# Column sums of a softmax: long and short rows of scores in alternation

### Which function is being tuned?

```python
scores = jnp.einsum('bhqd,bhkd->bhqk', q, k) / math.sqrt(d)
...
causal = jnp.where(j <= i, jnp.array(0.0, scores.dtype), neg)
scores = jnp.maximum(scores + causal, neg)
...
tmp_attn = jax.nn.softmax(scores.astype(jnp.float32), axis=-1).astype(scores.dtype)
tmp_sum = jnp.sum(tmp_attn, axis=-2)
_, topk_idx = jax.lax.top_k(tmp_sum, heavy_budget)
```

### Which lines change?

The list `parts`, which all engines follow, takes the rows q in the order 15, 0, 14, 1, ..., 8, 7 and no longer 15, 14, ..., 0. The parts of one row stay together, and nothing else is altered: places in `e`, rounds of column sums and the parts after which they are issued are the same.

```diff
-    parts = [(q, a, min((q + 1) * P - a * PART, PART)) for q in range(NT - 1, -1, -1) for a in range(-(-(q + 1) * P // PART))]
+    turns = [q for r in range(NT // 2) for q in (NT - 1 - r, r)]
+    parts = [(q, a, min((q + 1) * P - a * PART, PART)) for q in turns for a in range(-(-(q + 1) * P // PART))]
```

### What does the profiler show before the change?

How to read it: one execution, slowest core, us unless ns; L and a number is a source line. 1 busy time by engine, 2 the same in 40 slices (tenths; PEclk the granted TensorE clock), 3 DMA queues, 4 the chain that set the end, 5 groups by cost and what they waited for, 6 DMA issues and landing times. The chain is left out here.

```text
span 6855.4 us, 88414 instructions
## 1 busy us (share of the span) xinstructions
PE 5441.6 (79%) x29266; PEld 3952.9 (58%) x29266; DVE 4408.3 (64%) x6083; ACT 2494.9 (36%) x4668; POOL 2466.5 (36%) x2730
## 2 busy tenths in 40 slices
PE   1899968777777777777789989948787067896999
PEld 1688845555555555555557668837333056453887
DVE  3688868777777777777767732226676955673322
ACT  1455534333333333333356521112777000441211
POOL 0000036666666666666423211100000077670111
PEclk6999979888888888888899989969788566897999
DMA  4444442232222322232132110047321043543000
GB/s 133 164 171 163 164 133 62 69 81 69 62 64 70 79 67 63 70 78 69 41 109 86 45 62 19 19 134 257 77 55 38 0 96 93 109 96 126 28 19 34
DMA packets 662029, 578.97 MB, mean 84 GB/s; under 512 B 465952, under 2 KB 559472, under 8 KB 629680
## 3 DMA queue, kind: packets, MB, share of 16 engines
q1 hardware_dynamic: 660128, 572.42, 29.9%
q0 software_dynamic: 1536, 1.69, 0.1%
HBM read 390.19 MB, written 183.82 MB: 84 GB/s over the span
## 5 line engine op out<-in xcount | busy, mean ns | idle before, releaser
L303 PE MATMUL proj_acc<-proj_xn,proj_w 128*128 128x512 f32 x3072 | 698.9, 389 | 6.2 <-ACT proj_decay L369 5.4
L303 PEld LDWEIGHTS proj_acc<-proj_xn,proj_w 128*128 128x128 f32 x3072 | 576.0, 188 | 129.2 <-ACT proj_decay L369 8.4
L1565 POOL TENSOR_TENSOR scan_stage<-scan_X,scan_k 128x384 f32<-128x384 f32 (+3 forms) x448 | 467.2, 1071 | 480.3 <-PE scan_bc_ps L1360 469.4
L946 POOL TENSOR_TENSOR ffn_hid_low<-ffn_hid,ffn_hid_high 128x512 fp32r<-128x512 f32 x128 | 164.8, 1288 | 1092.8 <-ACT ffn_hid_high L936 1092.8
L999 DVE TENSOR_TENSOR ffn_hid<-ffn_gate,ffn_l 128x512 f32<-128x512 f32 x128 | 88.0, 688 | 585.1 <-PE ffn_l L882 352.2
L395 DVE SCALAR_TENSOR_TENSOR proj_y<-proj_raw,proj_cw,proj_y 128x2048 f32<-128x2048 f32 x144 | 338.5, 2351 | 121.6 <-ACT proj_y L344 110.3
L2266 DVE TENSOR_REDUCE csum_peak<-csum_sc 128x1 f32<-128x1024 f32 (+7 forms) x384 | 337.7, 910 | 116.9 <-PE csum_sc L2187 65.4
L882 PE MATMUL ffn_g<-ffn_xn,ffn_w 128*128 128x512 f32 x1536 | 374.1, 393 | 10.4 <-issue 10.4
L1723 DVE TENSOR_REDUCE scan_us<-scan_P 128x64 f32<-128x320 f32 x512 | 365.7, 714 | 17.6
L1360 PE MATMUL scan_bc_ps<-scan_stage,scan_ones 128*128 128x512 f32 x512 | 364.4, 801 | 11.8 <-POOL scan_stage L1565 10.0
L882 PE MATMUL ffn_l<-ffn_xn,ffn_w 128*128 128x512 f32 x1536 | 369.8, 390 | 0.0
(11 more groups left out here) (275 smaller groups left out, 13626.8 us busy)
## 6 DMA issues: line engine op xcount, KB each, us to landing
scan_abar<-decays SPq DMA_DIRECT2D x64, 1024.0 KB, 4.7
csum_qk<-qk SPq DMA_DIRECT2D x96, 256.0 KB
cmax_qk<-qk SPq DMA_DIRECT2D x96, 256.0 KB
attend_qk<-qk SPq DMA_DIRECT2D x96, 256.0 KB
xnT<-ln_xt SPq DMA_DIRECT2D x64, 256.0 KB, 3.8
proj_beta_rows<-beta SPq DMA_DIRECT2D x16, 1024.0 KB, 8.0
stream_k<-proj_y SPq DMA_DIRECT2D x16, 1024.0 KB, 3.9
stream_beta_k<-proj_resb SPq DMA_DIRECT2D x16, 1024.0 KB, 4.0
```

Source lines behind the costliest of these rows:

```text
L303: mm = pe.matmul(acc[:, (j * TT + t) % 8, :], w[:, u, wh, j, k, :], xn[:, xh, k, t * TOK:(t + 1) * TOK], start=(p == 0 and k == 0), stop=( ...
L1565: return pool.tensor_tensor(out, a, b, ALU.mult)
```

### How fast was the old version?

| | |
|---|---|
| time, median of 3 runs | 6848.62 us (6837.99 to 6852.76) |
| the profiled execution's own time | 6857.22 us |
| its span in the trace | 6855.4 us |
| PE, DVE, ACT, POOL busy over the span | 79%, 64%, 36%, 36% |
| mean granted TensorE clock | 0.876 |
| scores of the column sums (L2187) | 4820.9 to 5285.3 us |

### What was expected?

It took sequential turns of 1024-column parts through one buffer to bound the column sums: 26.4 + 1.3 + 2.4 = 30.1 us a head against 29.0, so 16 x 1.1 = 18 us slower, 6865 us, range 6820 to 6905.

### What happened to the run time?

New time over old: 1.0053, so slower.

| | before | after |
|---|---|---|
| median time | 6848.55 us (5 runs, 6837.99 to 6852.76) | 6886.78 us (5 runs, 6876.50 to 6892.89) |
| ratio, 95% interval | | 1.0053 (1.0041 to 1.0065) |
| span of the profiled execution | 6855.4 us | 6890.4 us |
| first score of the phase to the first load of the next phase | 4820.9 to 5302.53: 481.6 us | 4824.0 to 5333.32: 509.3 us |
| a head in the steady state | 29.16 us | 30.73 us |

The change made the kernel slower by 38 us. A head is measured from one copy-out of sums to the next: before (5199.89 - 4879.15) / 11, after (5317.47 - 4887.31) / 14. Before, the heads differ among themselves, from 28.2 to 31.3 us; after, each takes 30.7 or 30.8 us.

What follows compares the result with a forecast made beforehand.

Steps and rivals of the forecast that it cites:

- no order could gain more than 90 us of it: Column sums: ScalarE waits 5.6 us a head for a peak, so 16 x 5.6 = 90 us is all any order could gain.
- A turn of 3.3 us, eight to a head: Column sums: scoring to exponential 2.03 us, exponential 1.11, about 0.15 to next scoring; eight sequential turns make 26.4 us a head.
- The uneven buffers as the reason: Three score buffers: which part follows in which decides; 8,192 columns against 4,608 and 4,608, before 5,760, 5,888 and 5,760.
- What comes on top of eight turns: Each head: 1.3 us more at its end, and about 0.8 us in each of three groups with two rounds, 2.4 us.
- The size, 18 us slower forecast: Column sums: a head takes 30.1 us against 29.0, so 16 x 1.1 = 18 us slower.
- The rival, that an even mix might hold the clock up: TensorE's rounds: a higher clock saves about 0.9 us on two rounds of each head, ending at 6818 us; faster given 0.25.

### Why was the prediction right, and where it was off?

**The main cause.** The phase is bound by how few parts of scores can be on their way at once: three. A 1024-column part needs about 3.3 us from its exponential to that of the next 1024-column part in its buffer (a turn), and two shorter parts give ScalarE only about 1.5 us to do beside its 1.1 us. The new order puts a short row behind every long one, so each of the eight groups of three parts has one such turn, and seven of the eight end in 0.64 us or more of idle ScalarE (over the head's end the copies of the sums fill it); before, the short rows came together at the end of a head and ran there with 0.15 us of waiting in 4.97 us. Number that shows it: with the column sums left out, going from three to four buffers took the new order from 31.10 to 23.36 us a head, 6879.4 to 6751.6 us, and the new order was then no longer slower than the old one (23.85 us a head, 6760.2 us). These runs had the lower clock throughout, where a turn with three buffers takes 3.77 us, and the old order with three buffers was run only with two of the ten rounds of column sums kept: 29.92 us a head against 31.40 us of the new order. That the interleaving and not the head's new start costs the time is shown by two more runs: with row 0 alone moved behind row 15 a head took 27.79 us, and with the start of a head as before and the alternation kept 30.74 us, against 30.73 us with the whole change.

**That idle ScalarE is what to count, and no order could gain more than 90 us of it.** Counting it held: 1.51 of the 1.55 us that a head got longer are idle time of ScalarE, its own work of about 22.4 us a head (29.18 - 6.76) did not change. The ceiling of 90 us was not tested, and it came from the waits for a peak alone: by the idle time counted here, 6.76 us a head, it would be 108 us. The best order that was run, row 0 alone moved, gained 1.39 us a head.

**A turn of 3.3 us, eight to a head.** Held in size: three of the eight turns of a head took 3.29 us, each with one round of column sums in it and at the upper clock.

**The uneven buffers as the reason.** The prediction said that what decides is which part falls into which buffer: after the change one buffer takes 8,192 columns of a head and the others 4,608 each. This step failed. With the two parts of three long rows taken in the other order the buffers took 7,040, 5,760 and 4,608 columns, and the kernel took 6899.9 us, 1.0068 times the kernel before, no less than the 1.0053 times of the change alone. What the share missed is that the engines take the parts in order, so a 1024-column part also waits for the part ahead of it on each engine, whichever buffer it is in. That this in-order wait is what keeps the loss is argued from the rows; what the runs show is that the number of buffers matters, and that moving three of the 1024-column parts to another buffer gains nothing.

**What comes on top of eight turns: 1.3 us at the head's end and 0.8 us in each of three groups that hold two rounds of column sums.** The sum of 3.7 us came out at 4.3 us, but its parts were not right, and that they nearly cancelled was luck. The turn over the head's end took 4.41 us, 1.1 us over 3.3. Of the groups with two rounds the first took 5.71 us, 2.4 us over, with its rounds wholly or partly at the lower clock (1.94 and 1.54 us, not 1.06), the others 0.3 and 0.06 us over. The turn at the head's start took 3.77 us, 0.5 us that the sum did not have; the granted clock was 0.67 in these two turns, and 3.77 us is also what a turn takes where the clock is 0.50 throughout. Together a head took 30.73 us and not 30.1 us. Moving the rounds out of the first group did not help: the 5.71 us turn went, the same loss came back in later groups, and the kernel took 6887.8 us, 1.0041 times the kernel before.

**The size, 18 us slower forecast and 38 us measured.** The term that was mis-sized is the loss per head, 1.1 us where 1.57 us was measured, 7.5 us over 16 heads. The stretch behind the phase's last score is 1.6 us longer. About 7 us of the difference between the two traces lie outside the phase, 3.1 ahead of it and 4.2 behind it, and are not explained by the order of rows. The time of 6886.8 us fell inside the range of 6820 to 6905 us, above the 6865 us forecast.

**The rival, that an even mix might hold the clock up and bring the kernel to 6818 us.** The number did not follow from its own terms: 0.9 us on two rounds of each of 16 heads is 29 us, and off 6865 us that is 6836 us. Nor did the clock hold up: it was 0.85, 0.85 and 0.81 in three stretches of 100 us against 0.89, 0.87 and 0.88 before. The lower clock is not the cause of the loss, since with eight of ten rounds of column sums left out the new order still takes 1.48 us a head more than the old one, and there the old order has the lower clock of the two (0.55 against 0.57 to 0.61).

**What stays open.** Moving row 0 alone made the kernel faster than before by 0.27% (0.18 to 0.37). Which parts the rounds of column sums follow is the likely reason, and no run isolates it. That the engines' taking the parts in order is what keeps the loss when the buffers are shared more evenly is argued and not shown.

### What carries over to other kernels?

Where three engines hand a few buffers round, add up one full turn of the largest part (fill, reduce, use, back to fill) and compare it with the work that the other buffers give the last engine: if the turn is longer, the engines stand idle however much work is taken from one of them. Here leaving out eight of ten rounds of matmuls gained nothing, and a further buffer took a quarter off a head (31.10 to 23.36 us). While the ring is too short, a short piece between every two long ones gives too little work to cover the turn of the long ones; kept together, the short pieces ran with 0.15 us of waiting in 4.97 us. That is no rule for every order, as moving a single short row gained 0.27%, nor for a longer ring, where the alternation was 0.49 us a head ahead. Before spending on an order, look which engine's idle time it could fill and who ends that wait.

### What did the runs show of the hardware?

Leaving work of TensorE out did not make the phase shorter. With eight of ten rounds of column sums left out the granted clock between 4900 and 5200 us fell from between 0.87 and 0.89 to 0.55 in the old order, and the kernel took 1.0015 times the time of the one before; scoring 1024 columns took up to 1.22 us in either order, where it took 0.73 us at the upper clock. With no rounds at all it was 0.50, the lower of its two levels, 1.2 GHz, throughout. Yet with a fourth buffer the phase ran at 23.4 us a head at that same clock, ScalarE busy for 97.9 of 100 us. With three buffers the same clock made a turn 3.77 us and not 3.29 us: there TensorE's time lies in the chain that is waited for.
